# A gated linear recurrence block on TensorE: split input weight, gate behind u, second group's transposes and u ahead of the recurrence gate

**Profiler page.** One profiled execution on the slowest core, in us unless ns is written; L12 is line 12 of the kernel. 1 busy time (PEld: TensorE's weight loads), 2 busy tenths in 40 slices (PEclk: granted clock), 3 DMA queues, 4 the chain that ended last, 5 costly groups with the idle time before them and its releaser, 6 DMA issues.

```text
span 82.3 us, 996 instructions; the slowest of 8 cores (82.0 to 82.3 us)
## 1 busy us (share of the span) xinstructions
PE 76.2 (93%) x334; PEld 58.7 (71%) x334; DVE 71.8 (87%) x114; ACT 61.3 (74%) x85; POOL 15.1 (18%) x38
## 2 busy tenths in 40 slices
PE   2977899999999999999999999999999999999940
PEld 2976897444788888888864788888888874688810
DVE  0177899899999995999999999999999999999830
ACT  6015996979799649997999998999999999144000
POOL 4004007889896600000000000000000000000000
PEclk9999999999999999999999999999999999999999
DMA  0950800476672108960000000000000000000273
GB/s 8 275 163 7 304 14 3 124 215 158 266 201 57 71 0 222 216 244 22 0 0 0 0 8 0 0 0 0 0 0 0 0 0 0 0 0 0 113 269 127
DMA packets 3140, 6.36 MB, mean 77 GB/s; under 512 B 448, under 2 KB 704, under 8 KB 3136
## 3 DMA queue, kind: packets, MB, share of 16 engines
q1 hardware_dynamic: 3136, 6.31, 26.0%
HBM read 5.26 MB, written 1.05 MB: 77 GB/s over the span
## 4 chain that ended last, share of the span: by engine, by line
PE 79%; DVE 9%; DMA 4%; ACT 2%; issue 1%; DVEq 0%
PE psB L314 31%; PE psA L314 28%; PE psC L314 9%; PE psB L508 5%; PE psC L508 5%; DMA x_in<-x 4%; DVE stats L717 2%; DVE xk L767 2%; DVE xt_lo L750 2%; DVE xr L759 1%; PE psC L355 1%; ACT w_hi L557 1%; DVE xn L733 1%; ACT std L562 1%; ACT xt_hi L570 1%
## 5 line engine op out<-in xcount | busy, mean ns | idle before, releaser
L787 DVE SCALAR_TENSOR_TENSOR y<-u,par,y 128x512 f32<-128x512 f32 x18 | 12.6, 745 | 0.3 <-ACT y L590 0.3
L645 ACT ACT_TABLE_LOAD x9 | 11.5, 1283 | 0.9 <-PEq L1017 0.7
L314 PE MATMUL psA<-xt_hi,w_hi 128*128 128x256 f32 (+1 forms) x24 | 7.3, 373 | 0.0
L314 PE MATMUL psA<-y_hi,w_hi 128*128 128x512 f32 x18 | 7.1, 394 | 0.0
L314 PE MATMUL psA<-xt_lo,w_hi 128*128 128x512 f32 (+1 forms) x28 | 7.0, 343 | 0.0
L314 PE MATMUL psA<-y_hi,w_lo 128*128 128x512 f32 x18 | 7.0, 389 | 0.0
L314 PE MATMUL psB<-ident 128*128 128x128 f32 x28 | 5.3, 366 | 1.5 <-POOL minus_half L968 1.5
L314 PE MATMUL psA<-xt_hi,w_lo 128*128 128x256 f32 (+1 forms) x24 | 6.5, 340 | 0.0
L314 PEld LDWEIGHTS psB<-ident 128*128 128x128 f32 x28 | 5.0, 278 | 1.5 <-POOL minus_half L968 1.5
L717 DVE BATCH_NORM_STATS2 stats<-x_in 128x6 f32<-128x256 f32 x8 | 2.9, 414 | 3.0 <-DMA x_in<-x 3.0
L956 POOL TENSOR_SCALAR sp<-sp 128x3 f32<-128x3 f32 x6 | 5.3, 877 | 0.5
(11 more groups left out here) (134 smaller groups left out, 197.6 us busy)
## 6 DMA issues: line engine op xcount, KB each, us to landing
x_in<-x SPq DMA_DIRECT2D x4, 256.0 KB, 3.2
x_in<-x_t SPq DMA_DIRECT2D x2, 512.0 KB, 6.6
z<-weights SPq DMA_DIRECT2D x2, 384.0 KB, 4.3
w_full<-weights SPq DMA_DIRECT2D x3, 256.0 KB, 2.7
out_t<-acc SPq DMA_DIRECT2D x3, 256.0 KB, 2.4
a<-weights SPq DMA_DIRECT2D x1, 576.0 KB, 4.6
hb<-weights SPq DMA_DIRECT2D x1, 576.0 KB, 4.8
w_full<-weights SPq DMA_DIRECT2D x1, 384.0 KB, 4.1
```

What stands on the lines that cost most here:

```text
L314: return nc.tensor.matmul(dst, lhs, rhs, start=start, stop=stop)
L645: nc.scalar.activation(table_probe[:, 1 + n:2 + n], table_probe[:, 0:1], function)
L787: V.scalar_tensor_tensor(out=y[:, c, :], in0=u[:, c, at:at + T], scalar=pcol("conv_w", c * TAPS + n), in1=y[:, c, :], op0=ALU.mult, op1=AL ...
```

**Old kernel.**

| | before |
|---|---|
| measured time, median of 3 (us) | 84.76 (84.23 to 85.12) |
| span of the profiled execution, slowest core (us) | 82.3 |
| spans of the eight cores (us) | 82.0 to 82.3 |
| mean granted TensorE clock, core 4 | 1.000 |
| TensorE matmuls busy | 76.2 us, 93% |
| VectorE busy | 71.8 us, 87% |
| ScalarE busy | 61.3 us, 74% (of it 9 table loads, 11.5 us) |
| GpSimd busy | 15.1 us, 18% |

**Computes.**

```python
xn = layernorm(x)                                  # x: (8, 1024, 256)
gate, u = xn @ Wg.T, xn @ Wi.T                     # 256 -> 384
y = causal_conv(u, conv_w, taps=4) + conv_b        # one filter for each channel
ig = sigmoid(y @ lru_Wi.T + lru_bi)                # 384 -> 384
rg = sigmoid(y @ lru_Wg.T + lru_bg)
alpha = exp(-8 * softplus(lam) * rg)
beta = sqrt(1 - alpha**2 + 1e-6)
h[t] = alpha[t] * h[t-1] + beta[t] * ig[t] * y[t]  # scan over the sequence
hawk = (gelu(gate) * h) @ Wo.T                     # 384 -> 256
x_prev = xn shifted by one token
r = sigmoid((mu_r * xn + (1 - mu_r) * x_prev) @ W_r)
k = relu((mu_k * xn + (1 - mu_k) * x_prev) @ W_k) ** 2
out = x + hawk + r * (k @ W_v)
```

**Change tried.** The first product now takes `Wi` in two parts: each is rounded and split by itself, and the first three matmuls of u stand between the two halves of A's transposes, where four dummy matmuls stood. A's gate comes right behind u and ahead of k and r. B's transposes run inside A's input gate, ahead of its last nine matmuls, and B's u comes next, ahead of A's recurrence gate. The copy of u in SBUF is gone: the taps read u in PSUM, and GpSimd adds the three tokens carried from A to B. Normalising B and rounding y, W_k and W_r move to ScalarE; the rounding of B's mixed tokens and the squares of B's alpha move to VectorE. The loads are issued behind other products, two table loads fall away, and the last store is issued by ScalarE.

```diff
             load_weight("Wg")
             load_weight("W_k")
             sp_eng.wait_ge(u_ready[0], 1)
+            load_weight("lru_Wi")
             load_weight("W_r")
-            sp_eng.wait_ge(xr_ready, 1)
-            load_weight("lru_Wi")
-            sp_eng.wait_ge(k_ready, 1)
-            load_weight("lru_Wg")
-            sp_eng.wait_ge(r_ready, 1)
+            sp_eng.wait_ge(gate_ready, 1)
             load_x(B, 0)
             load_x(B, 1)
-            sp_eng.wait_ge(gate_ready, 1)
+            load_weight("lru_Wg")
+            sp_eng.wait_ge(k_ready, 1)
+            load_weight("Wo")
+            sp_eng.wait_ge(r_ready, 1)
             load_weight("W_v")
-            sp_eng.wait_ge(ig_ready[0], 1)
-            load_weight("Wo")
-            for g in range(GROUPS):
-                sp_eng.wait_ge(xn_ready, (g + 1) * TT)
-                sp_eng.dma_start(x_res[g], xt_groups[g]).then_inc(xres_loaded[g], 16)
+            sp_eng.wait_ge(xn_ready[0], HALF)
+            sp_eng.wait_ge(xn_ready[1], HALF)
+            sp_eng.dma_start(x_res[A], xt_groups[A]).then_inc(xres_loaded[A], 16)
+            sp_eng.wait_ge(xn_ready[2], TT)
+            sp_eng.dma_start(x_res[B], xt_groups[B]).then_inc(xres_loaded[B], 16)
...
+            def project_u_high(n, k):
                 if n == 0:
-                    pe.wait_ge(w_hi_ready["Wi"], 1)
+                    pe.wait_ge(w_hi_ready["Wi"], k + 1)
+                pe.wait_ge(xt_hi_ready, XT_STEP[n] + k + 1)
+                half_passes(n, w_hi, xt_hi, k, start=(k == 0))
...
             def project_gate(g):
                 if g == A:
                     pe.wait_ge(w_lo_ready["Wg"], 1)
+                    pe.wait_ge(xt_taken, XT_A)
...
             def project_r(g):
                 if g == A:
                     pe.wait_ge(w_loaded["W_r"], 16)
-                    pe.wait_ge(xt_taken, XT_A)
+                    pe.wait_ge(gate_taken, 1)
...
             def gate_product_as_y_comes(g, dst, name, ready):
...
+                for c in range(LATE):
+                    pe.wait_ge(conv_tap[0][c], g + 1)
+                for k in range(LATE):
                     pe.wait_ge(y_hi_ready[k], g + 1)
-                    passes(w_hi, k)
+                    passes(w_hi, k, range(LATE))
                 if g == A:
                     pe.wait_ge(w_lo_ready[name], 1)
-                for k in range(KH - 1):
-                    passes(w_lo, k)
-                pe.wait_ge(y_hi_ready[KH - 1], g + 1)
-                passes(w_hi, KH - 1)
-                passes(w_lo, KH - 1)
+                for k in range(LATE):
+                    passes(w_lo, k, range(LATE))
+                pe.wait_ge(conv_tap[0][LATE], g + 1)
+                if g == A:
+                    pe.wait_ge(u_tail_ready, 2)
+                for k in range(LATE):
+                    passes(w_hi, k, [LATE])
+                    passes(w_lo, k, [LATE])
+                pe.wait_ge(y_hi_ready[LATE], g + 1)
+                passes(w_hi, LATE, range(KH))
+                passes(w_lo, LATE, range(KH))
+                if g == A:
+                    transpose_B()
...
             keep_warm(WARM_UP)
             transpose_half(0)
-            keep_warm(KEEP_WARM)
+            project_u_high(0, 0)
             transpose_half(1)
-            project_u_half(0)
-            project_u_half(1)
+            project_u_high(0, 1)
+            project_u_weight_low(0)
+            project_u_low(0)
+            project_u_high(1, 0)
+            project_u_high(1, 1)
+            project_u_weight_low(1)
+            project_u_low(1)
+            project_gate(A)
             project_k(A)
             project_r(A)
-            project_gate(A)
             input_gate(A)
-            transpose_B()
+            project_u_B()
             recurrence_gate(A)
-            project_u_B()
             project_v_A()
...
+            def normalise(chunk, g, tiles):
+                act.wait_ge(shift_ready, chunk - 1)
+                for j in tiles:
+                    nc.scalar.activation(xn[:, j, :], x_in[g][:, j, :], ACT.Identity, scale=rstd[:, j:j + 1],
+                                         bias=shift[:, j:j + 1]).then_inc(xn_ready[chunk], 1)
...
+            def begin_y(g, c):
                 act.wait_ge(u_ready[c], g + 1)
-                nc.scalar.activation(u[:, c, at:at + T], u_psum[g][:, c, :], ACT.Copy)
                 if g == B:
                     act.wait_ge(iy_ready, 1)
-                nc.scalar.activation(y[:, c, :], u_psum[g][:, c, :], ACT.Identity,
+                nc.scalar.activation(y[:, c, :], u_psum[:, c, :], ACT.Identity,
                                      scale=pcol("conv_w", c * TAPS + HALO), bias=pcol("conv_b", c)
-                                     ).then_inc(u_taken[c], 1)
-            def gelu_gate(g):
-                act.wait_ge(gate_ready, g + 1)
-                if g == B:
-                    act.wait_ge(w_lo_ready["Wi"], 1)
-                    act.wait_ge(w_lo_ready["Wg"], 1)
-                nc.scalar.activation(z[g][:, :, :], gate_psum[g][:, :, :], ACT.Gelu).then_inc(gate_taken, 1)
+                                     ).then_inc(y_begun[c], 1)
...
             deviation(1)
-            take_xt_high(0)
-            round_weight("Wi")
-            take_xt(0)
-            take_xt_high(1)
-            take_xt(1)
+            for k in range(KD):
+                take_xt_high(0, k)
+                round_weight_part("Wi", k)
+            for k in range(KD):
+                take_xt_high(1, k)
             round_weight("Wg")
-            preload_table(ACT.Exp, 1)
-            act.wait_ge(minus_lam_ready, 1)
-            nc.scalar.activation(sp[:, 1, :], sp[:, 0, :], ACT.Exp).then_inc(setup_act, 1)
+            take_xt(0, half_tokens[0])
+            take_xt(1, half_tokens[1])
+            preload_table(ACT.Gelu, 1)
             act.wait_ge(p_loaded, 16)
             for c in range(KH):
-                take_u(A, c)
+                begin_y(A, c)
+            round_weight("lru_Wi")
+            gelu_gate_A()
+            high(A, 0)
+            high(A, 1)
             square_k(A)
-            round_weight("lru_Wi")
+            round_weight("lru_Wg")
+            round_weight("W_k")
             tanh_receptance(A)
-            round_weight("lru_Wg")
-            preload_table(ACT.Gelu, 2)
-            gelu_gate(A)
-            preload_table(ACT.Exp, 3)
+            high(A, 2)
+            round_weight("W_r")
             act.wait_ge(bias_ready, 2)
+            normalise(2, B, range(TT))
+            round_weight("Wo")
+            take_xt_high_B()
             for c in range(KH):
                 tanh_input_gate(A, c)
-            take_xt_B()
-            round_weight("Wo")
+            take_xt(2, slice(0, T))
+            for c in range(KH):
+                begin_y(B, c)
...
+            c, t = end_parts[-1]
+            act.wait_ge(outB_ready, len(end_parts))
+            nc.scalar.dma_start(out_groups[B][:, c, t], acc[B][:, c, t]).then_inc(out_stored, 16)
...
             def tap(g, n, c):
-                if n == HALO - 1:
-                    dve.wait_ge(u_taken[c], g + 1)
+                if n == HALO - 1 and g == A:
+                    dve.wait_ge(y_begun[c], 1)
+                elif n == HALO - 1:
+                    dve.wait_ge(carried[c], 1)
                 else:
                     dve.wait_ge(conv_tap[n + 1][c], g + 1)
-                at = LEAD - HALO + g * T + n
-                V.scalar_tensor_tensor(out=y[:, c, :], in0=u[:, c, at:at + T],
-                                       scalar=pcol("conv_w", c * TAPS + n), in1=y[:, c, :],
+                late = HALO - n
+                V.scalar_tensor_tensor(out=y[:, c, late:T], in0=u_psum[:, c, 0:T - late],
+                                       scalar=pcol("conv_w", c * TAPS + n), in1=y[:, c, late:T],
                                        op0=ALU.mult, op1=ALU.add).then_inc(conv_tap[n][c], 1)
-            def high(g, c):
-                dve.wait_ge(conv_tap[0][c], g + 1)
-                if g:
-                    dve.wait_ge(rg_ready[KH - 1], g)
-                V.tensor_copy(y_hi[:, c, :], y[:, c, :]).then_inc(y_hi_ready[c], 1)
+            def take_u_tail(c):
+                V.tensor_copy(u_tail[:, c, :], u_psum[:, c, T - HALO:T]).then_inc(u_tail_ready, 1)
...
             statistics(0, A, first)
             variance(0, first)
+            tile_statistics(A, HALF)
+            reciprocal_deviation(0, half_tiles[0])
             normalise(0, A, first)
-            statistics(1, A, second)
+            statistics(1, A, second[1:])
             variance(1, second)
+            reciprocal_deviation(1, half_tiles[1])
             normalise(1, A, second)
-            split_weight("Wi")
+            for k in range(KD):
+                split_weight_part("Wi", k)
             split_xt(0, half_tokens[0])
-            dve.wait_ge(halo_ready, 2)
-            difference(1, 0, HT)
             split_xt(1, half_tokens[1])
```

(156 more changed lines are left out.)

219 lines of the change are left out of this document (117 added, 102 removed).

**After the run.** New time over old: 1.023, so slower.

| | before | after |
|---|---|---|
| measured time, median of six before and three after (us) | 84.98 (84.23 to 85.35) | 86.88 (86.17, 86.88, 87.41) |
| ratio after to before | | 1.023, 95% interval 1.015 to 1.031 |
| spans of cores at full TensorE clock in the profiled execution (us) | 82.0 to 82.3 | 82.9 to 83.8 |
| start of the solid TensorE stretch, core 0 and core 3 (us) | 13.77, 13.70 | 12.69, 13.37 |
| end of the last matmul, core 0 and core 3 (us) | 79.03, 79.03 | 79.55, 80.55 |

The change made the kernel slower by about 2%; 84.5 us, 83.4 to 85.8, was predicted.

What follows compares the result with a forecast made beforehand. The prediction took TensorE's unbroken matmuls to bound the kernel. From 84.76 us it took 0.7 us for the earlier start and 0.1 us for the last store, added 0.5 us of waits, and forecast 84.5 us, range 83.4 to 85.8 us.

Steps and rivals of the forecast that it cites:

- TensorE bounds the kernel: From k's first matmul at 13.85 us to 79.10 us, unbroken matmuls, about 65.3 us of work; the change omits none.
- The solid stretch starts about 0.7 us earlier: Ahead of k: 0.4 us from u's earlier matmuls, 0.2 us of VectorE wait, 0.1 us waiting for the weight's rest.
- The 0.1 us for the last store from another queue: At the kernel's end: issuing the last store from another queue may gain 0.1 us.
- the 0.4 us of the sum: At u's start: three matmuls before the second half's transposes, reckoned at 0.96 us for six, gain 0.4 us.
- Waits of 0.5 us together: At B's earlier transposes and u: waits for GpSimd's scale, ScalarE's normalising, copy and tanh, priced together at 0.5 us lost.
- The strongest way to a slower kernel: Between input gate and B's u: VectorE and ScalarE 1 us late at two places, 2 us of waits, giving 86.0 us.

**Why the prediction was wrong.**

**The main cause.** The change made the kernel slower because a weight load, lru_Wg, now stops ScalarE ahead of work that TensorE needs at once, and ScalarE works in a fixed order; a second load, Wg, adds to it on some cores. Before, lru_Wg landed 4.0 to 5.3 us after its issue; ScalarE waited for it by up to 0.8 us, and TensorE did not wait at all, as what stood behind it was needed later. Now it is issued once the gate is done, right behind 512 KB of group B's x, lands 6.3 to 7.1 us after its issue, at 24.1 to 25.1 us, and the third part of y and the normalisings for B's transposes stand behind its rounding. On each of six cores at full clock B's transposes end 6.1 us after ScalarE starts on it, 1.6 to 2.4 us later than the matmul work ahead of them asks for.

On one chip, with Wg issued earlier and lru_Wg left where the change put it, the transposes were 1.2 to 2.7 us late and cores near full clock spanned 82.85 us in the median; with lru_Wg issued earlier too, 0.2 and 0.4 us late and 82.0 us, beside 82.3 us for the kernel before. The changed kernel was at 83.4 us on its own chip, where the kernel before spanned 82.0 to 82.3 us. So moving lru_Wg is worth 0.85 us on the typical core, and both loads together account for the 1.1 us that this core lost, the latter by a comparison of two chips. The measured time rose by 1.9 us; the 0.8 us beyond that is a wider distance of the slowest core from the typical one, of which the second cause is a part.

The Trainium skill, "TensorE: Matmul & The Clock Gate", section "Architectural detail: the array is 16× 32×32, not 1× 128×128", says that ACT (ScalarE) and DVE (VectorE) are strict FIFO. The trace agrees: ScalarE stood still for 1.09 us (core 0) and 1.83 us (core 3) with the rounding of W_k, which k had used as loaded from 16.8 us on, next in its order; the third part of y, ready at about 25.1 us on core 0, came to be rounded at 26.6 us behind the work that had piled up.

**The second cause.** Four dummy matmuls ahead of u were taken out and only three matmuls of u put there, which come 0.7 to 1.5 us after the transposes of A's first half, since they wait for the weight's rounding. Without the dummies the granted clock falls on some cores to 0.50, TensorE's 1.2 GHz, from about 8 to 11.5 us, and the core ends 1.8 us later (85.6 against 83.8 us at the same later clock). With lru_Wi, W_r and lru_Wg issued earlier and no dummies 9 of 40 cores fell; with the dummies back besides, 0 of 28, and 0 of 28 again with the dummies back and the loads as in the change. The fall also keeps the gain of the load moves from the measured time: with lru_Wg and Wg issued earlier and no dummies, the one execution without the clock of 0.81 still took 86.55 us, with the slowest core at a mean clock of 0.960. In the three executions of the changed kernel that its time rests on the slowest cores spanned 84.2, 85.4 and 84.9 us, the second at a mean clock of 0.975, which is that of the fallen cores; the time is the slowest core's. The trace of the changed kernel itself has no core that fell; by their mean clocks (0.973 to 0.980) 5 of its 42 cores without the 0.81 may have.

Point by point:

- "TensorE bounds the kernel, so the change can gain only ahead of k and lose only where TensorE waits anew": right. From the end of B's transposes to that of the last matmul it is 49.3 us on all six cores at full clock, and without the wait core 0's matmuls would take the 65.3 us that they took before.
- "The solid stretch starts about 0.7 us earlier": right in size, 1.08 us on core 0 and 0.33 to 1.01 us on the other five; it is 0.33 us on core 3, where Wg landed at 11.4 us. That a load could be late for the earlier gate was not in it. The 0.1 us for the last store from another queue was not gained: from the last matmul to the end it took 3.3 us, as before. Half of the 0.96 us that six matmuls of u took is 0.5 us, not the 0.4 us of the sum.
- "Waits of 0.5 us together": this step failed. Up to the end of B's transposes they were 1.6 to 2.4 us. It was reckoned from VectorE's work, and there it held: xr came up to 0.4 us late, the taps about in time. What it left out is a load: that lru_Wg would land 2.1 to 2.7 us later than before, behind B's x, and that B's normalising stands behind its rounding in ScalarE's order. The load's new place behind B's x and ScalarE's new order were in the diff.
- "The strongest way to a slower kernel is that VectorE and ScalarE run late, 2 us of waits, 86.0 us": the size and the places were right, the releaser was not; it was a DMA. The early place of B's transposes and u was no cost by itself: with lru_Wg and Wg issued earlier a core ran its matmuls from the gate on without a break, both still in their early place. Put back in their old place, with B's y behind A's recurrence gate in ScalarE's order, they made the kernel slower still, by 3.8 us on cores of like clock.
- The removal of the dummies was given no price. It can cost 1.8 us on a core, and with the loads moved at least one of four cores paid it in 7 of 10 executions.
- The time was taken from one core's chain. Before the change the cores spanned 82.0 to 82.3 us, since TensorE's solid stretch hid when each core's loads landed; after it 82.9 to 83.8 us. A chain that runs through loads passes their spread on, and the slowest core is measured.

What stays open: at full clock neither load nor dummies has a ratio with an interval of its own, as the chips of the experiments granted less; the prices of the loads are medians over single cores near full clock, and the changed kernel wasn't run on the chip of the moved loads. With the loads moved and the dummies back no core was read at full clock; at the same lower clock such cores spanned 83.8 us against 84.3 us before, but 83.8 us with the dummies alone too. How much of the 84.9 us of one slowest core at full clock was a late load isn't traced; with Wg unwaited, a core at full clock spanned 84.7 us when lru_Wg landed at 25.7 us.

**What to carry to other kernels.**

When work moves ahead, list what each engine's queue waits for in its new place, loads first: take the issue point, the bytes issued ahead of it and a landing time from the profile, and then all that stands behind it in the same engine's order. A load's rounding belongs behind the work that is ready, or its issue point has to move with the work. Before dummies come out, see that the work put in their place really starts as soon as they did, and read the granted clock of every core, as the slowest of eight is what is measured.

**What the runs showed of the hardware.**

- On cores where TensorE stood idle for 1.1 to 1.7 us between 6.3 and 8.2 us the granted clock fell to 0.50 on some and stayed at 1.00 on others. With lru_Wg and Wg issued earlier core 3 fell after 1.09 us, and core 2 of the same execution, after 1.35 us, did not; with Wg alone issued earlier a core kept 1.00 through 2.09 us. The length of the idle stretch alone doesn't tell which.
- Right behind 512 KB of x a load of 576 KB took 6.3 to 7.1 us from issue to landing on six cores; in the kernel before, issued 2.5 us after the load ahead of it, the same load took 4.0 to 5.3 us.
- With the clock at 0.81 from 13 us on, the changed kernel had no wait left in its chain on core 4: the same late loads cost nothing once each matmul took longer.
- The clock of 0.81 was granted to cores by twos: in the profiled execution of the changed kernel cores 4 and 5 had it and cores 6 and 7 kept 1.00. The Trainium skill, "TensorE: Matmul & The Clock Gate", section "What's actually happening", tells of a peak-current limiter that takes a whole die to 13/16 of the clock; the 0.81 agrees, but here half a die was at it, and the measurement decides.
